# A hybrid kernel of convolutional attention, gated window and experts: weights split inside the token loop, first five expert tiles among the last blocks' stages

### What is the reference?

```python
x = x + conv_attention(group_norm(x), Wq, bq, Wk, bk, Wv, bv, Wo, bo)   # 3 x 3 windows, [4, 256, 64, 64]
t = to_tokens(x)                                                         # 16384 tokens of 256
n = layer_norm(t); g = sigmoid(tanh(n @ Wp.T + bp) @ Wg.T)
t = t + windowed_sum(g * n, 64) / windowed_sum(g, 64)
n = layer_norm(t)
rw, re = top_k(softmax(n @ router_w.T), 2); rw = rw / rw.sum(-1)
out = n
for e in range(8):
    h = gelu(n @ w1[e] + b1[e])
    out = out + combine[:, e] * (h @ w2[e] + b2[e])
t = t + out
```

### What does the change do?

The splitting of a piece moves into the token loop, one piece in each of 16 steps: ScalarE makes the upper part in a small buffer `tops`, GpSimd subtracts (VectorE did), and the upper part is stored in DRAM (`highs`). `rT` and `band` become one tensor `parts`, laid out by parity, so that the upper parts of w1 come back by one load while the last block but one is done, and those of w2 after the last block. `whole_tiles` runs one step earlier, over one block fewer; the loads of the first rows wait for blocks up to 28 instead of 29. The last steps (C, D and E of the last block and what runs beside them) leave the token loop and are put in one explicit order among steps -2 to 4 of the expert loop. The second loop's buffers are laid out anew over those of the first, with other banks for its products. The four fills of list tails in each of two steps become two in each of four. LOAD, ADD and TURN shrink by 3.

```diff
+        highs = nc.dram_tensor("highs", [2, P, E * CC * C], f32).ap()
-        rT = sb("rT", [P, 2, 2, CC, BT], f32r)
-        band = sb("band", [P, 2, 2, CC, (ROWS + 2) * W], f32r)
+        RW = 2 * CC * BT
+        parts = sb("parts", [P, 2, RW + 2 * CC * (ROWS + 2) * W], f32r)
...
+        tops = lb("tops", [P, 2, CC * C], f32r)
...
-        def upper_parts(eng, e):
-            eng.activation(w1h[:, e, :, :].rearrange(flat), w1_s[:, e, :, :].rearrange(flat).bitcast(f32), ACT.Copy)
-            eng.activation(w2h[:, e, :, :].rearrange(flat), w2_s[:, e, :, :].rearrange(flat).bitcast(f32), ACT.Copy)\
-               .then_inc(split_h, 1)
-
-        def lower_parts(eng, e):
-            eng.wait_ge(split_h, e + 1)
-            eng.tensor_tensor(w1l[:, e, :, :], w1_s[:, e, :, :].bitcast(f32), w1h[:, e, :, :].bitcast(f32),
-                              ALU.subtract)
...
+        PIECES = 2 * E
+        SPLIT = 8
+        def piece(n):
+            return (w1_s, w2_s)[n % 2][:, n // 2, :, :].rearrange(flat)
+        def upper_part(eng, n):
+            if n == 0:
+                eng.wait_ge(w_experts, 16 * 2 * CC)
+            if n >= 2:
+                eng.wait_ge(split, n - 1)
+                eng.wait_ge(kept_high[n % 2], 16 * (n // 2))
+            eng.activation(tops[:, n % 2, :], piece(n).bitcast(f32), ACT.Copy).then_inc(split_h, 1)
+        def lower_part_of(eng, n):
+            eng.wait_ge(split_h, n + 1)
+            eng.tensor_tensor(piece(n), piece(n).bitcast(f32), tops[:, n % 2, :].bitcast(f32), ALU.subtract)\
+               .then_inc(split, 1)
+        def keep_upper_part(eng, n):
+            eng.wait_ge(split_h, n + 1)
+            eng.dma_start(highs[n % 2, :, n // 2 * CC * C:(n // 2 + 1) * CC * C], tops[:, n % 2, :].bitcast(f32))\
+               .then_inc(kept_high[n % 2], 16)
+        def upper_parts_back(eng, which, landed):
+            eng.dma_start((w1h, w2h)[which].rearrange("p e c n -> p (e c n)").bitcast(f32), highs[which, :, :])\
+               .then_inc(landed, 16)
...
 token loop, SyncE, each step:
+                if 0 <= it.off - SPLIT < PIECES:
+                    keep_upper_part(eng, it.off - SPLIT)
 token loop, ScalarE, end of each step:
+                if 0 <= it.off - SPLIT + 1 < PIECES:
+                    upper_part(eng, it.off - SPLIT + 1)
 token loop, GpSimd, start of each step, ahead of power(it, 1):
+                if 0 <= it.off - SPLIT < PIECES:
+                    lower_part_of(eng, it.off - SPLIT)
 token loop, VectorE:
-                if it.off == NB:
+                if it.off == NB - 1:
                     whole_tiles(eng)
...
-        LOAD, ADD, TURN = WHOLE + 15, WHOLE + 16, WHOLE + 17
+        LOAD, ADD, TURN = WHOLE + 12, WHOLE + 13, WHOLE + 14
...
-        xT_bank, h_bank, y_bank = (t_bank, o_bank), m_bank[2:4], s_bank
+        xT_bank, h_bank, y_bank, f_bank = (t_bank, o_bank), s_bank, (m_bank[1], m_bank[3]), (m_bank[0], m_bank[2])
...
 expert loop, SyncE:
             enter(eng, 1)
+            s_full[1].wait(eng, Iteration(None, NB - 2, NB), "BS3")
             for i in range(2):
-                eng.wait_ge(scattered[i], 32 * KT * ((NB - 2) // 2))
+                eng.wait_ge(kept_high[i], 16 * (PIECES // 2))
+            upper_parts_back(eng, 0, w1_back)
+            eng.wait_ge(tiles_here, 1)
+            for i in range(2):
+                eng.wait_ge(scattered[i], 32 * KT * ((NB - 2 - i) // 2))
...
                     if at_ == 0:
-                        eng.wait_ge(split, E)
+                        enter(eng, 2)
+                        s_full[1].wait(eng, Iteration(None, NB - 1, NB), "BS3")
+                        upper_parts_back(eng, 1, w2_back)
+                        eng.wait_ge(w1_back, 16)
+                        eng.wait_ge(split, PIECES)
...
 expert loop, TensorE (C_LAST, D_LAST, E_LAST are the steps NB, NB + 1 and NB + 2 of the token loop):
+            positions(C_LAST)
+            turn(tile_step(-2))
+            gated_turned(C_LAST, 0)
+            gated_turned(C_LAST, 2)
+            gate_product(C_LAST, 0)
+            gate_product(C_LAST, 2)
+            turn(tile_step(-1))
+            first(tile_step(0), 0)
+            first(tile_step(0), 1)
+            for k in range(KT):
+                window(C_LAST, k)
+            positions(D_LAST)
+            turn(tile_step(0))
+            body(tile_step(1))
+            positions(E_LAST)
+            body(tile_step(2))
+            body(tile_step(3))
+            body(tile_step(4))
+            list_tiles(eng)
+            tiles_loop(eng, NJ, body, first=5)
...
 expert loop, VectorE:
+            rows_placed(C_LAST)
+            second_norm(C_LAST)
+            rows_low(tile_step(-2))
+            mean_scaled2(C_LAST)
+            best_of(C_LAST)
+            gate_of(C_LAST)
+            weighed(C_LAST)
+            choices(C_LAST)
+            spreads(C_LAST)
+            summed_up(C_LAST)
+            rows_placed(D_LAST)
+            second_norm(D_LAST)
+            rows_low(tile_step(-1))
+            mean_scaled2(D_LAST)
+            best_of(D_LAST)
+            choices(D_LAST)
+            spreads(D_LAST)
+            hidden_low(tile_step(0))
+            rows_low(tile_step(0))
+            rows_placed(E_LAST)
+            rest = rest_of_tiles(eng)
+            next(rest)
+            body(tile_step(1))
+            next(rest)
+            body(tile_step(2))
+            next(rest)
+            body(tile_step(3))
+            body(tile_step(4))
             listed_tiles(eng)
-            tiles_loop(eng, NJ, body, first=1)
+            tiles_loop(eng, NJ, body, first=5)
```

More of the change, by code:

```diff
@@ L616, in hybrid @@
         split_h = sem("split_h")
+        kept_high = [sem(f"kept_high{i}") for i in range(2)]
+        w1_back = sem("w1_back")
+        w2_back = sem("w2_back")
+        tiles_here = sem("tiles_here")
         w_late = sem("w_late")
@@ L1137, in body @@
                     value_taken(it, 2)
[L1138 to L1143, removed]
+                if 0 <= it.off - SPLIT + 1 < PIECES:
+                    upper_part(eng, it.off - SPLIT + 1)
+            iterations_until(eng, body, NB - 1)
+            leave(eng, 1)
+            body(Iteration(None, NB - 1, NB))
+            leave(eng, 2)
+            return gated_rows, gated_taken, projected, gates_taken, gated_upper, scaled, fallen
         def whole_tiles(eng):
@@ L1507, in body, with rows_placed, second_norm, gate_of @@
                     block_means(eng, image_of(it, 7))
[L1508 to L1514, removed]
+            iterations_until(eng, body, NB - 1)
+            leave(eng, 1)
+            body(Iteration(None, NB - 1, NB))
+            leave(eng, 2)
+            def rows_placed(it):
+                placed(it)
+                sending(it)
+            def second_norm(it):
+                aggregates(it, 1)
+                variance(it, 1)
+            def gate_of(it):
+                dots(it, 0)
+                dots(it, 2)
+                opened(it)
+                closed(it)
+            def weighed(it):
+                for k in range(KT):
+                    gated_part(it, k)
+                routed_part(it)
+            def summed_up(it):
+                for k in range(KT):
+                    gates_turned(it, k)
+                    windowed(it, k)
+                taken[bank_of["Cwin3"]].wait(eng, it, "Cwin3")
+                statistics(it, 1)
+            return rows_placed, second_norm, mean_scaled2, best_of, gate_of, weighed, choices, summed_up, spreads
         def token_loop_gpsimd(eng):
@@ L1582, in body @@
                 n, b, d, s = (it.runs(x) for x in "NBDS")
-                if it.off == NB + 1:
-                    leave(eng, 1)
+                if it.off >= NB - 1 and it.off <= NB:
+                    leave(eng, it.off - NB + 2)
+                if 0 <= it.off - SPLIT < PIECES:
+                    lower_part_of(eng, it.off - SPLIT)
                 if d:
@@ L1687, in hybrid, with yy_slot, zz_slot @@
         rows_out = [sem(f"rows_out{i}") for i in range(YB)]
-        xT_bank, h_bank, y_bank = (t_bank, o_bank), m_bank[2:4], s_bank
+        xT_bank, h_bank, y_bank, f_bank = (t_bank, o_bank), s_bank, (m_bank[1], m_bank[3]), (m_bank[0], m_bank[2])
+        def yy_slot(at_):
+            return (at_ + 1) % YB
+        def zz_slot(at_):
+            return (at_ + 2) % WS
+        C_LAST, D_LAST, E_LAST = (Iteration(None, NB + n, NB) for n in range(3))
         def rest_of_tiles(eng):
+            tn_ready.wait(eng, D_LAST, "Dtn")
             n = [0]
@@ L1809, in body @@
                        .then_inc(w_here[slot], 16)
-                    if at_ == 0:
+                    if at_ == 1:
+                        full[bank_of["Cwin3"]].wait(eng, C_LAST, "Cwin3")
                         eng.dma_start(b2_all[:, :, :].rearrange(flat), b2.rearrange("e c -> (e c)").partition_broadcast(P))\
                            .then_inc(b2_in, 16)
+                if 0 <= it.off < 4:
```

(135 more changed lines are left out.)

250 lines of the change are left out of this document (108 added, 142 removed).

### Where does the old version spend its time?

How to read it: one execution, slowest core, us unless ns; L and a number is a source line. 1 busy time by engine, 2 the same in 40 slices (tenths; PEclk the granted TensorE clock), 3 DMA queues, 4 the chain that set the end, 5 groups by cost and what they waited for, 6 DMA issues and landing times. The chain is left out here.

```text
span 1294.4 us, 28775 instructions
## 1 busy us (share of the span) xinstructions
PE 1159.3 (90%) x7937; PEld 1047.6 (81%) x7937; DVE 1115.7 (86%) x4241; ACT 1010.1 (78%) x2186; POOL 769.2 (59%) x964
## 2 busy tenths in 40 slices
PE   3599999999999999999998249999999999999974
PEld 3588888888888898888887239999999999999962
DVE  6379998999989899989898858899999999999972
ACT  1478988888888888889898438888888888888842
POOL 2113776777766777777776544666555655555660
PEclk8699999999999999999999669999999999999985
DMA  8632544444452323223211197777999999999988
GB/s 296 197 93 69 159 125 137 132 130 144 122 166 80 100 69 98 77 87 102 69 60 60 46 335 251 247 246 247 304 338 344 345 342 349 345 339 351 333 277 295
DMA packets 132525, 255.78 MB, mean 198 GB/s; under 512 B 41489, under 2 KB 54801, under 8 KB 132113
## 3 DMA queue, kind: packets, MB, share of 16 engines
q1 hardware_dynamic: 97744, 165.57, 40.8%
q0 software_dynamic: 25920, 71.60, 14.8%
q10 hardware_dynamic: 8704, 16.78, 3.4%
HBM read 120.27 MB, written 100.68 MB: 171 GB/s over the span
## 5 line engine op out<-in xcount | busy, mean ns | idle before, releaser
L1834 POOL DMA_INDIRECT answers<-yy,dest_i x284 | 284.8, 1003 | 209.8 <-DVE yy L1987 121.1
L1556 POOL DMA_INDIRECT sent<-tn,slot_s x256 | 261.4, 1021 | 95.1 <-issue 68.8
L1532 POOL TENSOR_TENSOR rs<-ve,halves 128x4 f32<-128x4 f32 x64 | 101.4, 1584 | 140.0 <-DVE ve L1227 139.9
L1885 PE MATMUL s_bank<-band,hh 128*128 x568 | 165.3, 291 | 0.8 <-issue 0.8
L1935 ACT ACTIVATE hid<-m_bank,b_all 128x512 f32<-128x512 f32 x142 | 97.3, 685 | 81.6 <-PE m_bank L1868 81.5
L1885 PE MATMUL s_bank<-band,hl 128*128 x568 | 159.3, 280 | 0.0
L1885 PE MATMUL s_bank<-w_s,hh 128*128 x568 | 159.1, 280 | 0.0
L1969 ACT ACTIVATE zz<-xin 128x256 f32<-128x256 f32 x284 | 147.7, 601 | 10.2 <-ACT tn L1955 10.2
L786 PE MATMUL m_bank<-wvo,band 128*128 128x258 f32 x792 | 128.2, 305 | 21.3 <-ACT vv L962 19.8
L818 PE MATMUL o_bank<-vv,at 128*128 128x256 f32 x512 | 132.6, 381 | 1.5 <-DVE tt L1272 1.3
L786 PEld LDWEIGHTS m_bank<-wvo,band 128*128 128x128 f32 x792 | 107.2, 192 | 32.9 <-ACT vv L962 27.4
(11 more groups left out here) (256 smaller groups left out, 3293.4 us busy)
## 6 DMA issues: line engine op xcount, KB each, us to landing
xin<-sent SPq DMA_DIRECT2D x71, 524.0 KB
got<-answers SPq DMA_DIRECT2D x64, 512.0 KB, 6.3
w1hs<-rT SPq DMA_DIRECT2D x71, 256.0 KB, 3.9
w1ls<-w_s SPq DMA_DIRECT2D x71, 256.0 KB, 4.8
xs<-in_x SPq DMA_DIRECT2D x32, 512.0 KB, 4.5
raw<-in_x SPq DMA_DIRECT2D x32, 512.0 KB, 4.0
out_x<-tn ACTq DMA_DIRECT2D x32, 512.0 KB
answers<-yy,dest_i POOLq DMA_INDIRECT x284
```

What stands on the lines that cost most here:

```text
L1532: eng.tensor_tensor(rs[:, n, :], ve[:, n, :], halves[:, 0, 0:KT], ALU.pow).then_inc(root.sem, 1)
L1556: eng.indirect_dma_start(sent, bass.IndirectOffsetOnAxis(slot_s[:, par, j, k:k + 1], 0), tn[:, par, k, :], None).then_inc(scattered[par], 16)
L1834: eng.indirect_dma_start(answers, bass.IndirectOffsetOnAxis(dest_i[:, at_ % RING, k:k + 1], 0), yy[:, slot, k, :], None).then_inc(rows_out ...
L1885: last = eng.matmul(y_bank[half][:, k * C:(k + 1) * C], hx[:, par, f, ts], rhs, start=(n == 0), stop=(n == 3 * CC - 1))
```

### What were the times without the change?

| | before |
|---|---|
| median of the timed runs | 1296.49 us |
| profiled execution, its own time | 1296.15 us |
| its span | 1294.4 us |
| TensorE busy (matmul) | 1159.3 us, 90% |
| VectorE busy | 1115.7 us, 86% |
| ScalarE busy | 1010.1 us, 78% |
| GpSimd busy | 769.2 us, 59% |
| moved by DMA | 255.78 MB |
| TensorE's granted clock, mean | 0.953 |

### What happened to the run time?

About level: a run takes 0.41% more time than it did.

| | before | after |
|---|---|---|
| median of the timed runs | 1296.32 us (10 runs) | 1301.89 us (9 runs) |
| ratio, with its 95% interval | | 1.0041 (1.003 to 1.0053) |
| profiled execution, its own time | 1296.15 us | 1300.25 us |
| its span | 1294.4 us | 1298.5 us |
| TensorE / VectorE busy | 1159.3 / 1115.7 us | 1161.7 / 1109.4 us |

A forecast was written before the change was run, and what follows sets the result against it. The prediction took TensorE to bound both loops, and a chain of weight splits and late rows to set the end between them. Sum: 1296.5 - 20 - 7.5 + 2 = 1271 us, between 1259 and 1289 us; faster 0.93.

The forecast's parts named there:

- 20 us of an earlier start come through to the end: Between the loops: of some 28 us earlier first hidden product, 20 us remain as gain, given VectorE's work and shared DMA engines.
- the first product comes 28 us earlier: Between the loops: the expert loop's first hidden product starts near 728 us instead of 755.55 us, some 28 us earlier.
- splitting in 16 token steps costs 2 us: Token loop: 0.6 us of ScalarE and one GpSimd subtraction fit in each of 16 steps, with 2 us delay in all.
- the way to the other side: GpSimd slow or slowing VectorE, 16 steps growing 1.5 us each (24 us); only 9 of 20 us come: 1304 us; slower 0.05.
- three halves fewer in the tail give 7.5 us: Tail: output halves start three steps earlier, so three fewer remain there, 7.5 us of gain.
- The 2.5 us for a half: Tail: 14 halves take 9.7 us of adding and 25.7 us of waiting for their loads, 2.5 us each.

### Why was the prediction wrong?

The prediction was 1271 us; measured were 1301.9 us against 1296.3 us before. The main cause: the lead of the first tiles is lost where SyncE waits, in the order of its program, for two tables of VectorE. With the fills of the list tails put behind the weights of the next tiles and the list of the other tiles made one step earlier, and nothing else changed, the kernel took 1292.4 us (0.996 of before, 0.9946 to 0.9974) instead of 1.0041 and 1.0034 of before. The two waits decide the sign. They do not explain all that is missing to the prediction: also with both eased, 5.9 us of a 15.5 us lead are left at the 20th tile. To the lost lead the token loop adds a loss of its own, which outweighs what the end of the kernel gives back.

- **That 20 us of an earlier start come through to the end** is the step that failed. The first tile's hidden product was indeed 12.7 us earlier (755.55 to 742.86 us; I had expected 28 us), and the second 16.7 us. The third waited 13.12 us for weights that SyncE issued at 770.28 us, behind transfers that fill the ends of the experts' lists and had to wait for the last block's table until 766.33 us. With the fills moved behind them it started 11.8 us earlier, and then the seventh lost it again, because the ninth tile's rows, which stand in front of the seventh tile's weights, need the list that came at 804.49 us. The trace of the kernel before has a hint of it: its second tile waited 7.17 us for weights issued behind four such fills, though with the DMA engines busy for 0.95 of the time. I had weighed VectorE's work and the DMA engines' bytes, but not the order in which one queue waits. The DMA engines, which I took for a limit, were busy for 0.25 of the time from 745 to 766 us.
- **That the first product comes 28 us earlier** was mis-sized in the same way. The token loop was late by 3.7 us, and its last attention step grew from 18.2 to 25.0 us: the table of the first tiles stood in it before the last mask, TensorE waited 3.60 us, and its granted clock was 0.50 from 712 to 718 us. With the table put at the end of the step the kernel took 1297.85 us, and the changed one beside it 1301.6 us. The first loads were issued at 726.59 us, 18.0 us earlier than before, and from there to the first hidden product it took 16.3 us where it had taken 11.0; why was not tested.
- **That splitting in 16 token steps costs 2 us** was too little: the loop from block 0 to block 28 took 5.0 us more. With GpSimd's subtraction left out it took 1.0 us more than before, and with the subtraction but no fall of TensorE's clock (in the run with the output halves put back) 3.3 us more, so the subtraction costs 3.3 to 4.1 us and a fall of the clock 1.4. The subtraction takes 1.29 us and in four of the 16 steps falls together with a VectorE operation on two operands in SBUF, which takes 0.95 instead of 0.15 us. The prediction named this, GpSimd slowing VectorE, as the way to the other side; that mechanism was right, at about 4 us in all instead of 24; the loss itself is small beside the lead that went.
- **That three halves fewer in the tail give 7.5 us** was mis-sized. A half is the reading back and adding up of half a block's answers; started three steps earlier, the halves gave 3.0 us at the end and cost 1.3 us in three longer steps. With the halves put back the kernel took 1304.5 us (1.0054), about 2 us more than the changed one. The 2.5 us for a half were right, but ten halves need the stores of all 71 tiles in either kernel, and no earlier start of the loads moves those.
- The terms of the profile: -1.3 us up to the first block's row tails (not explained; between the profiled executions of the changed kernel and its variants this point lies anywhere from 120.2 to 122.0 us), +5.0 in the token loop, +2.1 between the loops, +1.3 and -3.0 for the halves make the 4.1 us between the spans.

What stays open: the timed gain of the later fills (4.3 to 5.2 us) is larger than its trace shows (0.9 to 3.1 us, by which execution of the changed kernel it is set against), and that of the run without the subtraction (1.8 to 2.7 us) smaller than its trace (4.1 us, from the fastest of ten executions). A kernel with both SyncE waits eased, the table moved and the subtraction taken off GpSimd, all at once, was not run, nor one that takes VectorE's work for the last block out of the tiles' way.

### What carries over to other kernels?

Where work is moved earlier, write down for the engine that issues the transfers what it waits for, in program order: a transfer that waits for a late table holds up every load behind it, and a lead of 12 us shown by the first tiles says nothing until that list has no late wait in it. The sign to look for is a stretch in which the issuing engine issues nothing, the DMA engines have room, and a product then waits for a load (here 748.64 to 766.33 us, 0.25, and 13.12 us). A term for the tail has to be counted from the last input that the tail needs, not from the number of pieces in it. And where idle time on GpSimd is filled with an operation that reads SBUF, look for short VectorE operations with two operands in SBUF beside it.

### What did the runs show of the hardware?

A GpSimd subtraction of 128x512 f32 took 1.28 to 1.30 us, 16 times out of 16. A VectorE `tensor_tensor` of 128x2 on two SBUF operands, started while it ran, ended 0.02 to 0.04 us after it, four times out of four; the mask operation of VectorE that reads one operand from PSUM kept its 0.47 us in the same place in other steps, and the batch statistics, with one operand, their time. The Trainium skill, "SBUF — State Buffer", section "Who interferes with whom", says that a VectorE instruction with two SBUF inputs contends with a GpSimd instruction that reads SBUF, that the shared port pair is an exclusive lock, and that the order of issue decides who blocks; the trace agrees (0.95 us instead of 0.15 us, and 0.14 us with the subtraction left out).

TensorE's granted clock fell once inside the token loop of the changed kernel, after waits of 0.84 and 0.93 us, from 1.00 to 0.50 (2.4 to 1.2 GHz), while the kernel before, with waits of 0.85 and 0.88 us at the same place, kept it; the windows of the changed kernel and, under them, of the kernel before:

```profile
core 0: us, PE busy (x) PEld busy (x) DVE busy (x) ACT busy (x) POOL busy (x), PEclk, DMA share, GB/s
436.00:438.00 2.00, 2.00 (x11) 2.00 (x11) 1.82 (x21) 1.38 (x6) 1.92 (x9) 0.50 0.00 0
```

```profile
436.00:438.00 2.00, 2.00 (x19) 2.00 (x18) 1.79 (x18) 0.98 (x4) 1.92 (x7) 1.00 0.00 0
```

The eight products of 128x136 that run here took 1.65 us at the one clock and 1.09 us at the other. The step with this fall was 1.4 us longer, and such falls came in other executions as well (0.83 from 490 to 500 us when the changed kernel ran again, 0.83 from 430 to 440 us without the subtraction; none in the token loop with the output halves put back).
